# Turning FFN weights one step earlier and keeping filler products on longer in a cross-attention and FP4 FFN kernel

## What was changed

The rounding of the weights on VectorE, its Abs on ScalarE and its multiplication on GpSimd stand one step earlier. TensorE turns gate's and up's weights in step 2 and down's at the head of step 3, now into up's PSUM bank, and ScalarE copies accordingly. The filler products stay on through step 1 in all five places and through step 2 in the first two.

```diff
@@ GpSimd, step
                 n = t - 3
-                if n == -1:
+                if n == -2:
                     pool.wait_ge(w_vec[G_GRID], 1)
                     nc.gpsimd.tensor_tensor(blocks(w_raw[:, :]), blocks(w_grid[:, :]), each_block(w_scale[:, :]),
@@ ScalarE, step
-                if n == 2:
+                if n == 1:
                     act.wait_ge(w_vec[G_SCALED], 1)
                     nc.scalar.activation(w_abs[:, :], w_scaled[:, :], ACT.Abs, scale=ROUND_FACTOR).then_inc(w_abs_done, 1)
...
                 n = t - 4
-                if n == 0:
+                if n == -1:
                     act.wait_ge(w_turned, 2)
                     copy(w_gate_t[:, :], gate_ps[:, 0:IP]).then_inc(w_kept, 1)
                     copy(w_up_t[:, :], up_ps[:, 0:IP]).then_inc(w_kept, 1)
+                if n == 0:
                     act.wait_ge(w_turned, 3)
-                    copy(w_down_t[:, :, :].rearrange("p c n -> p (c n)"), gate_ps[:, 0:IP]).then_inc(w_kept, 1)
+                    copy(w_down_t[:, :, :].rearrange("p c n -> p (c n)"), up_ps[:, 0:IP]).then_inc(w_kept, 1)
@@ TensorE
+            def turn_weight(w, bank):
+                for c in range(IC):
+                    last = nc.tensor.transpose(bank[:, c * P:(c + 1) * P], w_raw[:, w * IP + c * P:w * IP + (c + 1) * P],
+                                               ident_f[:, :])
+                last.then_inc(w_turned, 1)
...
             def step(t):
+                if t == 3:
+                    pe.wait_ge(w_kept, 2)
+                    turn_weight(2, up_ps)
...
                     turn(q_split[:, n % 3], qm_turned)
-                if -2 <= t < 1:
+                if -2 <= t < 3:
                     keep_busy(10)
...
                     turn(q_split[:, n % 3], q_turned)
-                if -3 <= t < 1:
+                if -3 <= t < 3:
                     keep_busy(10)
...
                 n = t - 3
-                if n == 0:
+                if n == -1:
                     pe.wait_ge(w_pool, 1)
-                    for w, bank in ((0, gate_ps), (1, up_ps), (2, gate_ps)):
-                        if w == 2:
-                            pe.wait_ge(w_kept, 1)
-                        for c in range(IC):
-                            last = nc.tensor.transpose(bank[:, c * P:(c + 1) * P],
-                                                       w_raw[:, w * IP + c * P:w * IP + (c + 1) * P], ident_f[:, :])
-                        last.then_inc(w_turned, 1)
+                    turn_weight(0, gate_ps)
+                    turn_weight(1, up_ps)
                 if in_grid(n):
                     wait(pe, gq_pool, n + 1)
                     wait(pe, ffn_vec[F_GATE], upto(n))
                     if n == 0:
-                        pe.wait_ge(w_kept, 3)
+                        pe.wait_ge(w_kept, 2)
...
                 scores_and_turned(n, m, 1)
-                if -2 <= t < 1:
+                if -2 <= t < 2:
                     keep_busy(10)
...
                     turn(k_split[:, n % 2], k_turned)
-                if -3 <= t < 1:
+                if -3 <= t < 2:
                     keep_busy(10)
...
+                    if n == 0:
+                        pe.wait_ge(w_kept, 3)
                     wait(pe, ffn_vec[F_H], n)
                     wait(pe, out_vec, n - H_LAG)
                     wait(pe, gq_kept, n + 1)
                     nc.tensor.matmul(up_ps[:, 0:I], gq_t[:, 0, :], w_up_t[:, 0:I], start=True, stop=True).then_inc(up_done, 1)
...
                 scores_and_turned(n, m, 0)
-                if -2 <= t < 1:
+                if -2 <= t < 2:
                     keep_busy(10)
```

## What the kernel has to compute

```python
def fp4_quant_dequant(x):
    """Blockwise FP4 (E2M1) quantize + dequantize along the last dim."""
    xb = x.reshape(shape[:-1] + (shape[-1] // BLOCK, BLOCK))   # BLOCK = 16
    scale = jnp.max(jnp.abs(xb), axis=-1, keepdims=True) / 6.0
    scale = jnp.maximum(scale, jnp.float32(1e-12))
    xn = xb / scale
    idx = jnp.searchsorted(_MID, jnp.abs(xn))
    q = _GRID[idx] * jnp.sign(xn) * scale
    return q.reshape(shape)

def fp4_linear(x, w):
    return jnp.einsum('bsk,nk->bsn', fp4_quant_dequant(x), fp4_quant_dequant(w))
...
gate = fp4_linear(x, w_gate)        # w_gate, w_up: (352, 128)
y = fp4_linear(x, w_up)
h = jax.nn.silu(gate) * y
return fp4_linear(h, w_down)        # w_down: (128, 352)
...
x = x + _L0_xattn_ref(ctx_2048, _layernorm(x, axis=-1), L0_xattn_b, itok_Bx1_68_817)
x = x + _L0_ffn_ref(_layernorm(x, axis=-1), L0_ffn_w_gate, L0_ffn_w_up, L0_ffn_w_down)
```

## Where the time went without the edit

| what | before |
|---|---|
| median of 3 runs | 271.34 us |
| the profiled execution: its time, its span | 272.37 us, 270.6 us |
| PE busy (TensorE products) | 251.0 us (93%) |
| DVE busy (VectorE) | 229.3 us (85%) |
| ACT busy (ScalarE) | 216.4 us (80%) |
| POOL busy (GpSimd) | 202.8 us (75%) |
| mean granted TensorE clock | 0.975 of full speed |

### One profiled run, no edit

How to read it: one execution, slowest core, us unless ns; L and a number is a source line. 1 busy time by engine, 2 the same in 40 slices (tenths; PEclk the granted TensorE clock), 3 DMA queues, 4 the chain that set the end, 5 groups by cost and what they waited for, 6 DMA issues and landing times. The chain is left out here.

```text
span 270.6 us, 9632 instructions
## 1 busy us (share of the span) xinstructions
PE 251.0 (93%) x3387; PEld 197.8 (73%) x3387; DVE 229.3 (85%) x581; ACT 216.4 (80%) x426; POOL 202.8 (75%) x426
## 2 busy tenths in 40 slices
PE   5499778799999999999999999999999999998969
PEld 4488556567777777777777777777777776676769
DVE  5565955599999999999999999999999999866740
ACT  2346775899999999999999999999999998754220
POOL 3745686588888888888888888888888876765340
PEclk9799975999999999999999999999999999999999
DMA  4998000000000000000000000000000000000000
GB/s 119 322 321 256 1 2 1 2 2 0 4 23 4 19 4 22 2 21 5 22 2 22 2 22 4 22 1 23 2 22 1 23 2 23 0 23 22 0 22 22
DMA packets 11583, 9.56 MB, mean 35 GB/s; under 512 B 720, under 2 KB 10768, under 8 KB 11536
## 3 DMA queue, kind: packets, MB, share of 16 engines
q1 hardware_dynamic: 11536, 8.95, 11.1%
HBM read 6.85 MB, written 2.10 MB: 33 GB/s over the span
## 5 line engine op out<-in xcount | busy, mean ns | idle before, releaser
L723 PEld LDWEIGHTS s_ps<-k_rows,q_rows 26*128 26x128 f32 x512 | 33.5, 185 | 22.3 <-ACT k_rows L410 16.9
L713 PE MATMUL rows_ps<-ident_f,q_split 128*128 128x128 f32 x256 | 42.2, 289 | 5.5 <-POOL q_split L325 3.6
L723 PE MATMUL s_ps<-k_rows,q_rows 26*128 26x128 f32 x512 | 42.5, 283 | 2.7 <-ACT k_rows L410 2.3
L683 DVE TENSOR_REDUCE neg_max<-s_ps 128x8 f32<-128x1024 f32 x32 | 38.8, 1213 | 6.2 <-PE s_ps L723 6.2
L633 DVE TENSOR_REDUCE neg_max<-s_ps 128x8 f32<-128x1024 f32 x32 | 39.0, 1218 | 4.7 <-PE s_ps L723 4.6
L727 PE MATMUL st_ps<-qm_rows,k_rows 28*128 28x128 f32 x512 | 42.5, 283 | 0.0
L370 POOL TENSOR_TENSOR gq<-g_grid,g_scale 128x480 f32<-128x480 bf16 x34 | 34.1, 1004 | 9.2 <-DVE g_grid L573 9.0
L713 PEld LDWEIGHTS rows_ps<-ident_f,q_split 128*128 128x128 f32 x256 | 29.1, 145 | 12.5 <-issue 6.4
L739 PE MATMUL o_ps<-probs,v_pad 128*32 128x128 f32 x1024 | 36.3, 285 | 1.3 <-ACT probs L444 1.3
L403 POOL TENSOR_TENSOR g_scaled<-g_in,g_inv 128x480 f32<-128x480 f32 x34 | 34.1, 1004 | 2.5 <-PE gate_ps L822 1.5
L727 PEld LDWEIGHTS st_ps<-qm_rows,k_rows 28*128 28x128 f32 x512 | 33.5, 185 | 1.2 <-issue 1.2
(11 more groups left out here) (93 smaller groups left out, 608.8 us busy)
## 6 DMA issues: line engine op xcount, KB each, us to landing
kv_all<-in_ctx_dram SPq DMA_DIRECT2D x1, 3072.0 KB, 20.1
out_dram<-x_all SPq DMA_DIRECT2D x16, 128.0 KB, 1.8
kv_all<-in_ctx_dram SPq DMA_DIRECT2D x1, 768.0 KB, 6.6
x_all<-in_x_dram SPq DMA_DIRECT2D x1, 384.0 KB, 4.8
kv_all<-in_ctx_dram SPq DMA_DIRECT2D x1, 256.0 KB, 3.5
w_raw<-in_L_ffn_w_down_dram SPq DMA_DIRECT2D x1, 176.0 KB, 4.0
x_all<-in_x_dram SPq DMA_DIRECT2D x1, 128.0 KB, 2.1
w_raw<-in_L_ffn_w_gate_dram SPq DMA_DIRECT2D x1, 128.0 KB, 3.4
```

The costliest lines, as they stand in the source:

```text
L683: nc.vector.tensor_reduce(neg_max[:, HC:H], scores, AX_X, ALU.max, negate=True).then_inc(max_vec[MAX1], 1)
L713: last = nc.tensor.transpose(rows_ps[:, i, :], src[:, 4 * i:4 * i + 4].rearrange("p h s d -> p (h s d)").bitcast(F32), ident_f[:, :])
L723: last_s = nc.tensor.matmul(s_ps[:, e, i, :], q_rows[at, n % 2, i, :], k_rows[at, n % 3, i, :], start=True, stop=True)
```

## A guess before measuring

One overlong step in the pipeline fill (12.08 us against 6.58) was taken to pass whole to the end, through weight turns and low clock. -3.1 - 1.7 + 1.1 + 0.5 = -3.2 us gave 268.1 us, between 265.9 and 270.3.

## Measured

The kernel now needs 0.77% less time.

The changed kernel takes 269.99 us (median of 8 runs, 268.23 to 270.17), against 271.52 us for the kernel before in runs on the same chip (median of 8, 271.04 to 273.23). The ratio is 0.9923, 95% interval 0.9895 to 0.9951: 1.3 to 2.9 us less.

What follows compares the result with a forecast made beforehand.

Steps and rivals of the forecast that it cites:

- The block leaves step 3, -3.1 us: Pipeline fill, step 3: nine weight turns and two hand-overs between the attention output's turn and gq's turn go, saving 3.1 us.
- Longer filler products hold the clock through step 3, -1.7 us: TensorE, 42 to 46 us: fillers hold 2.4 GHz, saving half of some 3.4 us on the chain to the late scores.
- Six turns come back in step 2, +1.1 us on TensorE and +0.5 us for ScalarE's copies: Step 2: two blocks of three turns, 0.55 us each at full clock, plus 0.5 us for copies before an Exp.
- Down's three turns cost nothing: Down's three weight turns land where TensorE waits for GpSimd anyway, so they were put at nothing.
- Rounding on VectorE and ScalarE costs about nothing: The weights' rounding moves into gaps of an earlier step on VectorE and ScalarE, costing about nothing.
- The sum: Whole kernel: the terms -3.1, -1.7, +1.1 and +0.5 us together give -3.2 us.
- The strongest case against, 272.8 us: 70 fillers delay scores 3 us, turns and copies cost 1.6, against 3.1; clock falls anyway. Slower by over 0.3%: chance 0.05.

## Review

### Why the prediction came out where it did

**The cause.** The kernel got 1.3 to 2.9 us faster because the nine turns of the FFN weights, with two hand-overs to ScalarE and back, no longer stand in TensorE's queue ahead of the first turn of gq. They held it for 3.08 us in the kernel before, and for nothing after. With this move alone, without the longer filler products, the kernel took 268.26 us (267.05 to 268.86 us in three runs on another chip), against 271.7 us for the kernel before on either chip and 269.6 us for the whole change. With the fillers alone it took 271.97 us, no gain. Runs without any fall of the clock on record say the same, though a record can miss one: six of the kernel before took 269.73 to 270.27 us, two of the move alone 266.51 and 267.05 us, and one of the whole change 268.98 us.

**The block leaves step 3, -3.1 us: right.** The gap between the attention output's turn and the turn of gq went from 3.08 us to an overlap of 0.17 us.

**Longer filler products hold the clock through step 3, -1.7 us: wrong.** This is the step of the prediction that failed. The added fillers ended in the middle of step 2. TensorE was then busy for 0.84 of 2.00 us, the clock fell to 1.2 GHz at 41.9 us, and the weighing took 1.94 us as before. The fillers did remove the earlier low stretch (33.9 to 37.3 us in the move alone), but that one cost only 0.46 us on the third step (8.22 us from one row maximum to the next without the fillers, 7.76 us with them), and the fillers' own time on TensorE cost 0.88 us on the second (5.93 us without them, 6.81 us with them). On balance they cost about 0.4 us in the traces: 35.68 against 35.26 us over five steps with the move, 39.28 against 38.81 us without it. By the medians of the whole change and the move alone they cost 1.3 us (269.6 against 268.26 us), so how much they cost stays open. Without the move their effect in step 3 was real in the one trace, 1.46 us, but there the clock fell again in the next step and took 1.64 us back. What the low stretch left in step 3 is worth was measured by filling the one wait ahead of it with 20 more products: the long step went from 7.91 to 6.66 us, so 1.25 us, somewhat under my 1.7. A part of the 1.7 us did come, but not through the fillers: the low stretch of step 3 was 6.8 us long before the change and 3.4 us after it, and 3.4 us in the move alone as well.

The Trainium skill, page "TensorE: Matmul & The Clock Gate", section "What's actually happening", says that the half rate is the default and activity lifts it. The traces agree in kind: the clock fell behind the stretch at 0.84 of 2.00 us, and in the one trace with that wait filled (1.93 of 2.00 us) it did not. The same section says that the monitor runs free of the kernel's start, so that the point of change varies from run to run. The traces agree: at the start of the kernel, where all kernels run the same instructions, the turn of k at about 13.2 us ran at full speed in some executions (0.61 us) and at half speed in others (1.06 us). In step 3, both traces of the changed kernel show a fall, and with the rounding put back to its old step the one trace shows none, with TensorE busy 1.42 of 2.00 us.

**Six turns come back in step 2, +1.1 us on TensorE and +0.5 us for ScalarE's copies: too high.** Comparing the kernel with longer fillers but weights unmoved to the changed one, both at full clock there, the third distance between row maxima went from 7.26 to 7.76 us, 0.5 us. The rest presumably ran in time that this step had spare, which no run isolates.

**Down's three turns cost nothing: wrong by a part.** I had put them in a wait of TensorE for GpSimd. They start at 41.76 us, when the masked q is ready to be turned at about 41.4 us, so they do not fill a wait. They pushed that turn to 42.41 us, 0.65 us, at half clock. No kernel here isolates what that is worth at the end: with the clock up (20 more fillers) they delayed it by 0.38 us, and the step was still 6.66 us long, no longer than a steady one.

**Rounding on VectorE and ScalarE costs about nothing: right with the longer fillers.** With them its old and new place give the same first two distances between row maxima, 13.19 us together. VectorE's grid pass delays one row maximum by 0.3 us in the first distance, and that comes back in the next. Without them the move gained 0.52 us there (12.32 instead of 12.84 us), before any turn of a weight, so the early rounding was worth something that the fillers then took.

**The sum.** Over five steps the traces give -4.17 us in the long step, +0.30, +0.05 and +0.45 us in the three ahead of it and +0.24 us behind: -3.13 us. I had written -3.2 us. That the two agree is luck, as the number came about differently: the fillers did not hold the clock, the six turns cost about a third of what I had put, and the rest of the long step was also 0.89 us shorter (from the row maximum to the end of the attention output's turn 7.73 us before, 6.84 us after). Of these, 0.54 us lie between the start of q's turn and the end of the attention output's (1.55 us before, 1.01 us after), which ran at full clock again from 45.3 us. The long step is 7.91 us without the added fillers too.

The measured medians differ by less than the traces, 1.53 us, though the profiled executions themselves differ by 2.68 us. The median after, 269.99 us, is 1.9 us above the 268.1 us that I named and near the upper end of my range, 270.3 us, which I had tied to the clock falling again in step 3, as it did. The kernel before ran mostly near 271.5 us, and its profiled execution (272.37 us) was one of the slower ones. The single traces cannot say what its other executions had in place of that, so this part stays open.

**The strongest case against, 272.8 us, did not happen, but parts of it did.** Its main term was that the added filler products delay scores by 3 us. They delayed them by 0.88 us in one step. Its other condition, that the clock falls all the same, held.

### What to carry to other kernels

One-time work that other work does not need until later belongs before the first moment at which it blocks an in-order queue. Look for the long step in the fill of the pipeline, and read what stands between two products that could follow each other. In these traces filler products paid only where TensorE waited and where they reached up to the dense work that they were to protect: placed earlier they left or moved the low stretch of the clock, and placed where the engine had work they cost part of their own time. Where two traces differ ahead of the place that was changed, take that difference out first, as with the 0.44 us here.

### What the runs showed of the hardware that I had not expected

- The same rounding passes changed what GpSimd took for its small copy. In the kernel before, the copy of the values into `v_pad` at 29.13 us took 1.51 us while VectorE's pass over 1152 columns ran from 29.12 to 30.48 us, and it ended 0.16 us behind it. With the pass a step earlier it took 0.30 us. In two more traces with the pass in its old place (the fillers alone, and the rounding put back) the copy took 1.21 us and also ended 0.16 us behind the pass:

Timeline of the kernel before, first of GpSimd, then of VectorE:

```profile
29.13 1.51 POOL L303 TENSOR_SCALAR v_pad<-kv_all 128x128 f32<-128x128 f32 x1 [1.83 <-PE o_ps L739]
...
29.12 1.36 DVE L573 SCALAR_TENSOR_TENSOR w_grid<-w_abs,w_shifted 128x1152 bf16<-128x1152 bf16 x1
```

Timeline of GpSimd in the changed kernel:

```profile
27.98 2.15 POOL L364 TENSOR_TENSOR w_raw<-w_grid,w_scale 128x1152 f32<-128x1152 bf16 x1
30.09 0.30 POOL L303 TENSOR_SCALAR v_pad<-kv_all 128x128 f32<-128x128 f32 x1
```

  The Trainium skill, page "SBUF — State Buffer", section "🔬 SBUF: two separate sides", says that VectorE and GpSimd share a port pair that one of them holds for a whole instruction, among others for a VectorE operation with two inputs in SBUF. The rows agree: the copy ends just behind the pass, which reads `w_abs` and `w_shifted`.
- The same instructions at the start of the kernel ran at half speed for a different time from one execution to the next, and the first row maximum moved with it, from 17.90 to 19.20 us. In step 3, 1.25 us hang on whether the clock falls. A kernel whose median moves by 1 us may have moved only in this.
- The recorded clock can miss a stretch at half speed: at 11.09 us it is 1.00 in the trace of the changed kernel, and 20 filler products took 2.34 us there against 1.29 us at full speed. The durations of equal products show it.
- A TensorE stretch at half clock cost far less than it seemed to when it lay ahead of other engines' work: without the added fillers the weighing was 0.85 us longer in step 2 (1.93 against 1.08 us), with the turns behind it slower as well, and the distance between row maxima there only 0.46 us. The other pair of kernels, with the weights unmoved, gives 0.05 us (7.31 against 7.26 us).
